# Scan inputs of every fourth unit moved from VectorE to GpSimd, with a copy of B in SBUF made by ScalarE

## What was changed

The input of each unit with t = 3 is no longer made by VectorE between the scans of unit t = 2. ScalarE copies the quad's B from PSUM to a new buffer `b_copy` after its decays of t = 2, once VectorE has made the input of t = 2. GpSimd multiplies `replica` by `b_copy` in its turn for t = 1, ahead of the weighting of the unit t = 1. TensorE spreads the next quad's B once the copy is made, and its place in TensorE's order moves.

```diff
+        b_copy = sb("b_copy", [128, L])
...
+        input_ready = steps("input_ready", [key for key in scan_units if key[2] < 3])
+        pool_input_ready = steps("pool_input_ready", [key for key in scan_units if key[2] == 3])
+        b_copied = steps("b_copied", [(hf, q) for hf in range(DHALVES) for q in range(QUADS)])
...
@@ GpSimd, phase_b
                 for n, key in enumerate(scan_units[:-1]):
                     hf, q, t = key
+                    if t == 1:
+                        if q == 0:
+                            pool.wait_ge(replicated[hf * 4 + 3].sem, replicated[hf * 4 + 3].at(j, "u"))
+                        pool.wait_ge(b_copied.sem, b_copied.at(j, (hf, q)))
+                        if n >= 1:
+                            pool.wait_ge(state_ready.sem, state_ready.at(j, (scan_units[n - 1], 1)))
+                        pool.tensor_tensor(db_u[:, (n + 2) % 3, :], replica[:, hf, 1, 3, :], b_copy[:, :], ALU.mult).then_inc(pool_input_ready.sem, 1)
                     pool.wait_ge(state_ready.sem, state_ready.at(j, (key, 1)))
@@ ScalarE, phase_b, after the two decays of the unit
+                    if t == 2:
+                        act.wait_ge(input_ready.sem, input_ready.at(j, key))
+                        if n > 2:
+                            act.wait_ge(pool_input_ready.sem, pool_input_ready.at(j, scan_units[n - 3]))
+                        act.activation(b_copy[:, :], flat(b_rep), ACT.Copy).then_inc(b_copied.sem, 1)
@@ TensorE, phase_b
                 for n in range(len(scan_units) + LAG):
-                    if n < len(scan_units) - 1:
-                        hf, q, t = scan_units[n]
-                        if t == 3:
-                            pe.wait_ge(input_ready.sem, input_ready.at(j, scan_units[n]))
-                            spread_b((q + 1) % QUADS)
...
                     if n >= LAG:
                         sum_states_of(n - LAG)
+                    if n % 4 == 2 and n < len(scan_units) - 2:
+                        pe.wait_ge(b_copied.sem, b_copied.at(j, scan_units[n][:2]))
+                        spread_b((scan_units[n][1] + 1) % QUADS)
@@ VectorE, scan_half and phase_b
-                        dve.wait_ge(input_ready.sem, input_ready.at(j, key))
+                        ready = pool_input_ready if key[2] == 3 else input_ready
+                        dve.wait_ge(ready.sem, ready.at(j, key))
...
-                    if t < 3:
+                    if t < 2:
                         make_input(n + 1)
                     scan_half(n, 1)
```

More of the change, by code:

```diff
@@ L262, in build @@
         decay_ready = steps("decay_ready", scan_halves)
-        input_ready = steps("input_ready", scan_units)
+        input_ready = steps("input_ready", [key for key in scan_units if key[2] < 3])
+        pool_input_ready = steps("pool_input_ready", [key for key in scan_units if key[2] == 3])
+        b_copied = steps("b_copied", [(hf, q) for hf in range(DHALVES) for q in range(QUADS)])
         state_ready = steps("state_ready", scan_halves)
@@ L433, in phase_b @@
                     sp.wait_ge(decay_ready.sem, decay_ready.at(j, ((0, QUADS - 1, 3), 1)))
-                    sp.wait_ge(input_ready.sem, input_ready.at(j, (0, QUADS - 1, 3)))
+                    sp.wait_ge(pool_input_ready.sem, pool_input_ready.at(j, (0, QUADS - 1, 3)))
                     for name in "kq":
@@ L937, in project_y @@
                     if hf == 0:
-                        pe.wait_ge(input_ready.sem, input_ready.at(j, last_unit))
+                        pe.wait_ge(pool_input_ready.sem, pool_input_ready.at(j, last_unit))
+                        pe.wait_ge(b_copied.sem, b_copied.at(j, last_unit[:2]))
                     for m in range(2):
```

## What the kernel has to compute

```python
dt = softplus(dbl[..., :DT_RANK] @ W_dt + b_dt)
Bm = dbl[..., DT_RANK:DT_RANK + D_STATE]
Cm = dbl[..., DT_RANK + D_STATE:]
A = -exp(A_log)

def step(h, inp):
    dt_t, b_t, c_t, x_t = inp
    dA = exp(dt_t[:, :, None] * A)
    h = dA * h + dt_t[:, :, None] * b_t[:, None, :] * x_t[:, :, None]
    y = einsum('bdn,bn->bd', h, c_t)
    return (h, y)
```

## The kernel as it stood

| what | value |
|---|---|
| time, median of 3 (lowest to highest) | 1091.56 us (1088.74 to 1092.88) |
| profiled execution, its own time and its span | 1095.19 us, 1093.4 us |
| busy PE, DVE, ACT, POOL | 775.5 (71%), 847.9 (78%), 586.3 (54%), 310.3 us (28%) |
| window 960:1093, most of it the last scan stage: PE, DVE, ACT, POOL busy | 71.59, 122.47, 49.05, 69.28 of 133 us |
| `make_input` (L1227, DVE, 128x1024), x128 | 153.4 us, mean 1199 ns |
| scans with a start of 0 or carried state (L1253, DVE, 128x512), x256 in all | 1203 and 1280 ns median |
| weighting (L487, POOL, 128x1024), into `probs` from `conv` x84, from `pre` x40 | mean 2370 and 2009 ns |
| `u<-dt,xc` (L498, POOL, 128x1024), x4 | mean 2700 ns |
| mean granted TensorE clock | 0.858 of full speed |

### Its profile

The page is one execution under the profiler, slowest core; times in us unless marked ns, Lnnn a source line. Parts: engine busy times, 40 slices in busy tenths (PEclk is TensorE's granted clock), DMA queues, the critical chain, the costliest instruction groups (busy, mean ns, idle before and its releaser), DMA issues. The chain is left out here.

```text
span 1093.4 us, 14281 instructions
## 1 busy us (share of the span) xinstructions
PE 775.5 (71%) x4819; PEld 372.2 (34%) x4856; DVE 847.9 (78%) x937; ACT 586.3 (54%) x949; POOL 310.3 (28%) x152
## 2 busy tenths in 40 slices
PE   3399958998566579899556768999666567635456
PEld 1267726656211115555311214655411111111111
DVE  1265435779899985588899996595899997789997
ACT  5298727688544425778644434767743332343342
POOL 2000000000366630000266650000155562036564
PEclk8599979999787899999888789998967788658789
DMA  6700240001900620000630250000640000072000
GB/s 239 179 30 31 61 114 1 1 1 71 332 3 30 148 55 3 2 1 21 253 132 29 76 108 20 1 1 1 229 156 0 0 1 19 0 275 110 1 0 19
DMA packets 28796, 75.31 MB, mean 69 GB/s; under 512 B 2736, under 2 KB 8880, under 8 KB 28464
## 3 DMA queue, kind: packets, MB, share of 16 engines
q1 hardware_dynamic: 28720, 74.35, 21.1%
HBM read 57.56 MB, written 16.78 MB: 68 GB/s over the span
## 5 line engine op out<-in xcount | busy, mean ns | idle before, releaser
L660 ACT ACTIVATE bank<-shared,minus_a 128x512 f32<-128x512 f32 x256 | 176.5, 692 | 260.0 <-DVE conv L1253 166.0
L487 POOL TENSOR_TENSOR probs<-conv,c_rep 128x1024 f32<-128x1024 f32 x84 | 198.9, 2370 | 198.1 <-DVE conv L1253 155.0
L1062 DVE TENSOR_REDUCE neg_max<-bank 128x1 f32<-128x1024 f32 x128 | 156.1, 1222 | 87.7 <-PE bank L773 87.0
L931 PE MATMUL bank<-probs,par 128*32 128x512 f32 x512 | 199.5, 724 | 26.8 <-POOL probs L487 26.7
L585 ACT ACTIVATE probs<-bank,neg_max 128x1024 f32<-128x1024 f32 x128 | 144.5, 1129 | 67.8 <-DVE neg_max L1062 65.9
L574 ACT ACTIVATE shared<-bank 128x512 f32<-128x512 f32 x256 | 139.7, 603 | 66.8 <-PE bank L791 66.6
L1227 DVE TENSOR_TENSOR t_buf<-shared,bank 128x1024 f32<-128x1024 f32 x128 | 153.4, 1199 | 2.7 <-DMA shared<-scan_dram 2.7
L791 PE MATMUL bank<-par,probs 128*128 128x128 f32 x1024 | 136.6, 277 | 10.8 <-ACT shared L574 10.7
L498 POOL TENSOR_TENSOR u<-dt,xc 128x1024 f32<-128x1024 f32 x4 | 10.8, 2700 | 448.8 <-DVE dt L1211 448.8
L791 PEld LDWEIGHTS bank<-par,probs 128*128 128x128 f32 x1024 | 120.2, 143 | 41.1 <-ACT shared L574 9.6
L1253 DVE TENSOR_TENSOR_SCAN conv<-bank,conv,t_buf 128x512 f32<-128x512 f32 x88 | 112.7, 1280 | 2.5
(11 more groups left out here) (152 smaller groups left out, 908.0 us busy)
## 6 DMA issues: line engine op xcount, KB each, us to landing
shared<-scan_dram SPq DMA_DIRECT2D x64, 512.0 KB, 7.3
shared<-parts_dram SPq DMA_DIRECT2D x64, 256.0 KB, 7.5
parts_dram<-bc_work SPq DMA_DIRECT2D x16, 384.0 KB, 2.6
scan_dram<-dt SPq DMA_DIRECT2D x8, 512.0 KB, 5.1
scan_dram<-u SPq DMA_DIRECT2D x8, 512.0 KB, 5.1
shared<-raw_dram SPq DMA_DIRECT2D x1, 3392.0 KB, 13.6
x_in<-x_dram SPq DMA_DIRECT2D x4, 512.0 KB, 6.5
out_dram<-u SPq DMA_DIRECT2D x4, 512.0 KB, 2.6
```

What stands on the lines that cost most here:

```text
L487: pool.tensor_tensor(weighted[:, n % 3, :], states[n % 3], c_rep[:, q, :], ALU.mult).then_inc(weighted_ready.sem, 1)
L660: act.activation(decay[(2 * n + m) % 3], replica[:, hf, 0, t, m * HALF:(m + 1) * HALF], ACT.Exp, scale=minus_a[:, tile * QUADS + q:tile * ...
L931: last = pe.matmul(y_acc[m][t * 32:(t + 1) * 32, :], sum_states, weighted[:, n % 3, m * HALF:(m + 1) * HALF], start=False, stop=(q == QUAD ...
L1062: dve.tensor_reduce(neg_max[:, s:s + 1], flat(scores[s % 2]), AX.X, ALU.max, negate=True).then_inc(max_ready.sem, 1)
```

## Expected

VectorE was taken to bound the scan stages. A gain of 26 us, less 4 x 1.2, 4 x 1.7 and some 2 us, left about 12 us: 1079.5 us predicted, range 1069 to 1089 us.

## Timing with the edit

Faster: a run takes 1.5% less time than it did.

The changed kernel took 1077.01 us (median of 4 runs, 1073.06 to 1077.18) beside 1090.15 us for the kernel before (1088.07 to 1092.88): the ratio is 0.9852, with a 95% interval of 0.9822 to 0.9882, so 13 us faster. Its profiled execution has a span of 1075.4 us and a granted TensorE clock of 0.892 (0.858 before).

The account below looks back on a forecast made before the run.

Parts of the forecast that it names:

- VectorE sets the pace, and a quad gets 0.92 us shorter, not 1.20 us: Scan stages: other engines wait for VectorE; dropping its 1.2 us multiplication shortens a quad of about 14.1 us by 0.92 us.
- The new chain of copy and multiplication just fits, with waits of 0 to 0.2 us: After t = 2's input: copy 1.03 us, GpSimd's multiplication about 2.35 us, handovers: 3.5 us within VectorE's three scans, some 3.6 us.
- the strongest way to the other side: GpSimd's multiplication takes 2.7 us or more, t = 3 scans wait 0.4 us or more: about 1095 us; slower given 0.09.
- GpSimd's lateness costs 1.2 us at the first gating of each image, 4.8 us in all: At the change of half: weightings 2 to 4 us later add 1.2 us to VectorE's 0.70 us wait, four times.
- The last sum of an image ends 1.7 us later, counted from the last quad's start, 6.8 us in all: Image end: last two weightings run one after the other behind the new input, so about 1.7 us later, four times.
- the last quad gains nothing: At an image's end the 0.92 us saving is lost, so 28 of the 32 quads count.
- Some 2 us for tiles still loading and small waits: Deduction of some 2 us from the gain for first tiles still loading and small waits.
- The sum: 28 x 0.92 = 26 us, less 4 x 1.2, 4 x 1.7 and some 2 us: about 12 us gained.

## Afterwards

### Why the prediction was right, and which terms were mis-sized

The forecast was 1079.5 us, about 12 us faster; measured were 1077.01 us and 13.1 us. The main cause of the outcome is that VectorE, which sets the pace of the scan stages, has one multiplication less in each quad. When VectorE made that input again, with the copy of B and TensorE's new order kept, the kernel took 1093.04 us (ratio to the kernel before 1.0025, interval 0.9997 to 1.0054): the gain was gone. In that kernel TensorE also had one more wait, and the third image's stage was 3.4 us longer than in the kernel before; in the other three images the copy and TensorE's order made at most 1.2 us of the gain. The granted TensorE clock rose with the change, from 0.858 to 0.892, but isn't the cause: in the last image's quads that hold nothing but the scan VectorE is never idle for more than 0.11 us, before or after.

- **VectorE sets the pace, and a quad gets 0.92 us shorter, not 1.20 us.** Right. The last image's undisturbed quads went from 14.08 to 13.17 us, the scans of t = 2 from 2.23 to 1.31 us apart. The 1.2 us multiplication ran partly in the shadow of the first scan, whose last state the second one needs: without it the second scan still starts 1.31 us after the first.
- **The new chain of copy and multiplication just fits, with waits of 0 to 0.2 us.** Right. The copy took 1.02 us and GpSimd's multiplication 2.35 us (median), and the scan that needs it started 1.20 to 1.35 us after the one before it, against 1.19 us in the kernel before (one quad of images 1 and 2 has another instruction in between, before and after). GpSimd's work came to 11.0 to 11.4 us in a quad of 13.17 us, a little under the 11.6 us forecast. GpSimd took 2.35 us and not the 2.7 us of the strongest way to the other side, so that one did not come about.
- **GpSimd's lateness costs 1.2 us at the first gating of each image, 4.8 us in all.** Right in kind, too large. VectorE's wait there grew by 0.79, 0.79, 0.34 and 0.42 us, 2.3 us in all. It takes both halves of the change: with GpSimd multiplying for nobody and VectorE still making all inputs, that wait was 0, 0.04, 1.43 and 0.43 us, against 0, 0, 1.46 and 0.78 us without GpSimd's multiplication. The lateness itself had been put too high, at 2 to 4 us: in the last image's quads the weighting of t = 1 started 2.17 us later, counted from the quad's first scan, and that of t = 2 only 1.05 us (0.70 us in the last quad), as GpSimd had been idle for 1.1 to 1.4 us ahead of each.
- **The last sum of an image ends 1.7 us later, counted from the last quad's start, 6.8 us in all.** This was the term most mis-sized. It came 0.70, 0.70, 0.06 and 0.45 us later, 1.9 us in all. GpSimd's last weighting ended only 0.70 us later in each image (13.50 instead of 12.80 us after the quad's first scan in the last one). In the first two images that alone moved the gating, which follows it by 6.20 us in both kernels. In the last image the gating follows VectorE's own last weighting by 2.00 us in both kernels, and a mechanism was missing: that weighting, whose operands all lie in SBUF, took 2.58 us beside one of GpSimd's instead of 1.22 us and ended 0.45 us later. In the third image TensorE started the last two sums only 16.3 us after the quad's first scan in both kernels, at a granted clock of 0.77 of full speed. That the last quad gains nothing was right: with the last quad of each image left to VectorE, the stretch from that quad's start to the gating was 0.70, 0.70 and 0.45 us shorter in images 1, 2 and 4 than in the changed kernel. It was 1.61 us shorter in the third image, too, but at a granted clock of 1.00, so this part isn't shown to be the change's.
- **Some 2 us for tiles still loading and small waits.** Too small, and a mechanism was missing. Over the first seven quads of the images 28 x 0.92 = 25.8 us were due; the starts of the scans show 17.9 us gained, or 20.2 us without the 2.3 us of the first gatings. So 5.6 us went elsewhere. 2.1 us of them is one instruction of VectorE in the third image, a normalisation from SBUF to SBUF that took 0.79 us before and 2.92 us beside GpSimd's new multiplication. The other 3.5 us lie in the first three images, where the quads also hold work for the next image or layer; in the first two images waits of about 0.15 us ahead of the scan of t = 3, and one of 0.5 us in each for GpSimd's weighting, are part of it. What the rest is stays open.
- **The sum.** Terms that I had too large (7.4 us) and too small (3.6 us) partly cancelled: the stages are 16.0 us shorter in the traces, where I had 12 us. That the time came this close is in part luck. The times, 13.1 us apart, lie nearer to the forecast than the traces do, as the two profiled executions weren't equally typical: the profiled one of the kernel before took 1095.19 us, 5.0 us above the median, the profiled one of the changed kernel 1077.18 us, 0.2 us above it. The two traces differ by 18.0 us, 2 us more than their stages, because stretches outside the scan stages differ by 2 us, and the kernel with all inputs on VectorE, which wasn't faster, had those stretches equally short (130.68 and 126.85 us between the first stages, against 130.59 and 126.84 us in the changed kernel and 132.70 and 130.13 us before). So they are not the change's.

The price of GpSimd's new work was also measured alone: with VectorE still making all inputs and GpSimd's product thrown away, the kernel took 1100.46 us against 1093.04 us without that multiplication, 7.4 us, and VectorE's scans and its multiplications from PSUM kept their durations. In the traces 3.5 us of this lie in the last quads (1.55 us of them in the third image, where the granted clock was lower, too), and 2.1 us in the third image's normalisation. So the gain is what VectorE saves less what GpSimd's lateness and the instructions that it holds up cost.

The Trainium skill, "Perfetto Trace Analysis", section "Optimizing Scalar/DVE Operations", warns that GpSimd and VectorE share an SBUF port, "so offloading operations between those two might not help". Here it helped, by 13 us, since the instructions that VectorE runs in these stages, scans and multiplications, nearly all read one operand from PSUM, and those weren't slowed (1.20 and 1.28 us with GpSimd busy or not).

### What to carry to other kernels

An instruction taken from the pacing engine is worth the change in the distance between its neighbours' starts, not its duration: look in the trace for two neighbours that already run without one between them (here 1.31 us against 2.23 us, so 0.92 us and not 1.20 us). When the work goes to an engine that feeds the end of a stage, follow that engine's row through its idle times to see how much of the lateness is left at each place where the pacing engine waits for it (here 0.70 us of 2.17 us), and look there whether the last round is better left as it was: at the end of an image that gave back 1.85 us over three images. Before loading GpSimd more, list VectorE's instructions that read and write only SBUF in the same stretch, as each can be held up for the length of one of GpSimd's.

### What the runs showed of the hardware that was not expected

Whether VectorE and GpSimd run side by side depended on where VectorE's operands lie. VectorE's multiplication of the inputs took 1.20 us beside a busy GpSimd with B in PSUM. With the input of t = 3 made by VectorE from the copy of B in SBUF it took 2.22 us on average and the kernel 33.8 us more than with B in PSUM; the 29 of 32 that were issued beside an instruction of GpSimd all ended 1.08 us after it, and the other 3 took 1.19 to 1.20 us. The last weighting of an image, all in SBUF, took 1.22 us with GpSimd idle, and 2.58 us in the changed kernel's last image, where it was issued 0.85 us into one of GpSimd's; it too ended 1.08 us after that. A normalisation with its one array in SBUF (0.79 us) took 2.92 us beside GpSimd's new multiplication, though its row starts 0.03 us ahead, and ended 0.55 us after it; where it started 0.17 us ahead of a weighting, as in the kernel before, it was GpSimd's multiplication behind it that took 2.85 us instead of 2.35 us. The Trainium skill, "SBUF — State Buffer", section "SBUF: two separate sides", says that the pair of ports which both engines use is locked for a whole instruction, by a VectorE instruction with two SBUF inputs or in a 2-port mode, or by one of GpSimd's, and that the other waits. By that rule the held instruction ends its own length after the holder, and the trace agrees: 1.08 us after, for instructions of 1.2 us, 0.55 us after, for one of 0.79 us, and no slowing of those with an operand in PSUM.

GpSimd's multiplication of 128x1024 had more than one length: 2.00 us from the states in `pre`, 2.35 us from those in `conv` and from `replica` and `b_copy`, and 2.70 us for `u<-dt,xc`. The runs don't show what sets it.
